# Score matmuls over 32 rows in four row strips instead of 64 rows in two

## What was changed

A score matmul contracts over 32 rows (four heads) instead of 64 (eight heads), in four row strips in turn. A key's copy keeps one head out of four, that is one head in every strip of 32 rows, so there are four copies instead of eight, and `key_slot` writes half as many columns. The number of matmuls, their moving columns (4 * 77 = 308), their stationary columns (128), the order of the parts and the PSUM banks stay as they were. The two groups of a unit, which read the same 64 rows before, now read two different strips.

```diff
-        head_mask = sb("head_mask", [P, HH])
+        head_mask = sb("head_mask", [P, J])
...
-        k_slot = [curs_r[:, at:at + 4 * J * KEYS].rearrange("p (c g j k) -> p c g j k", c=2, g=2, j=J) for at in (2 * T, 0)]
+        k_slot = [curs_r[:, at:at + 2 * J * KEYS].rearrange("p (c j k) -> p c j k", c=2, j=J) for at in (2 * T, 0)]
...
                 for part, k in ((0, k_hi), (1, k_lo)):
-                    nc.gpsimd.tensor_tensor(k_slot[slot][:, part].rearrange("p g j k -> p (g j) k"),
-                                            k[:, one].bitcast(F32).to_broadcast([P, HH, KEYS]),
-                                            head_mask[:, :, None].to_broadcast([P, HH, KEYS]), ALU.mult).then_inc(s_k_slot, 1)
+                    nc.gpsimd.tensor_tensor(k_slot[slot][:, part], k[:, one].bitcast(F32).to_broadcast([P, J, KEYS]),
+                                            head_mask[:, :, None].to_broadcast([P, J, KEYS]), ALU.mult).then_inc(s_k_slot, 1)
...
-            nc.vector.tensor_reduce(head_mask[:], ident[:].rearrange("p (u j d) -> p j u d", u=2, j=HH),
+            nc.vector.tensor_reduce(head_mask[:], ident[:].rearrange("p (u j d) -> p j u d", u=H // J, j=J),
                                     mybir.AxisListType.XY, ALU.add).then_inc(s_mask, 1)
...
-                rows = slice(64 * half, 64 * half + 64)
                 for step, (qp, kp) in enumerate(((0, 1), (1, 0), (0, 0))):
-                    for g in range(2):
-                        last = nc.tensor.matmul(ps_score[:, 2 * half + g, 0:J * KEYS], q_slot[rows, slot, qp],
-                                                k_slot[slot][rows, kp, g].rearrange("p j k -> p (j k)"),
-                                                start=(step == 0), stop=(step == 2))
+                    for g in (2 * half, 2 * half + 1):
+                        rows = slice(32 * g, 32 * g + 32)
+                        last = nc.tensor.matmul(ps_score[:, g, 0:J * KEYS], q_slot[rows, slot, qp],
+                                                k_slot[slot][rows, kp].rearrange("p j k -> p (j k)"),
+                                                start=(step == 0), stop=(step == 2), tile_position=(32 * g, 0))
                 last.then_inc(s_score, 1)
```

## The program it belongs to

```python
# x (16, 128, 128); ctx (16, 77, 128); 16 heads of 8
def xattn(q, k, v, ...):
    qp = split(q @ wq.T + bq, 16)
    kp = split(k @ wk.T + bk, 16)
    vp = split(v @ wv.T + bv, 16)
    score = einsum('bhqd,bhkd->bhqk', qp, kp) / sqrt(8)
    attn = softmax(score, axis=-1)
    val = einsum('bhqk,bhkd->bhqd', attn, vp)
    return merge_heads(val) @ wo.T + bo

x = x + xattn(layernorm(x), ctx, ctx, ...)
x = x + ffn(layernorm(x), ...)    # 4 rounds of a gated mixture of 4 experts, top 2
```

## The kernel as it stood

| | |
|---|---|
| median of 3 runs | 585.84 us (583.17 to 586.4) |
| the profiled execution: its own time, its span | 585.3 us, 583.2 us |
| TensorE matmul busy | 533.5 us (91%) |
| TensorE weight load busy | 439.6 us (75%) |
| VectorE busy | 428.7 us (74%) |
| ScalarE busy | 401.4 us (69%) |
| GpSimd busy | 94.0 us (16%) |
| granted TensorE clock, mean of the span | 0.872 |
| granted clock, 100 to 140 us | 0.50, TensorE busy 36.29 us of 40 |
| granted clock, 235 us to the end | 1.00, TensorE busy 340.78 us of 348 |
| L871, the score matmuls | 192, busy 55.6 us |
| L871, share of the chain that ended last | 8% |

### One profiled run, no edit

One profiled execution on the slowest core, in us unless ns is written; L12 is line 12 of the kernel. 1 busy time (PEld: TensorE's weight loads), 2 busy tenths in 40 slices (PEclk: granted clock), 3 DMA queues, 4 the chain that ended last, 5 costly groups with the idle time before them and its releaser, 6 DMA issues.

```text
span 583.2 us, 8518 instructions
## 1 busy us (share of the span) xinstructions
PE 533.5 (91%) x2800; PEld 439.6 (75%) x2800; DVE 428.7 (74%) x695; ACT 401.4 (69%) x640; POOL 94.0 (16%) x149
## 2 busy tenths in 40 slices
PE   4567979989797899999999999999999999999994
PEld 4346878888686688788778878877878877878883
DVE  5786897777967966776875866777768677696665
ACT  3637766667664676776777777777677677677772
POOL 4783455353421100000000000000000000000000
PEclk9755665555659799999999999999999999999999
DMA  8100000000000030110030030030020003003101
GB/s 248 39 1 1 1 0 1 0 0 0 0 1 2 0 146 0 75 72 2 1 145 0 0 145 0 0 145 0 0 109 36 0 19 126 1 0 146 36 1 36
DMA packets 8219, 22.38 MB, mean 38 GB/s; under 512 B 1211, under 2 KB 6024, under 8 KB 7176
## 3 DMA queue, kind: packets, MB, share of 16 engines
q1 hardware_dynamic: 8200, 22.13, 10.5%
HBM read 20.95 MB, written 1.18 MB: 38 GB/s over the span
## 4 chain that ended last, share of the span: by engine, by line
PE 82%; DVE 8%; issue 3%; ACT 3%; SPq 2%; DMA 1%; ACTq 0%; DVEq 0%
PE ps L816 21%; PE ps L818 20%; PE ps L817 20%; PE ps L882 9%; PE ps L871 8%; PE ps L972 2%; DMA w12s<-in_w 1%; DVE shift L587 1%; PE ps L894 1%; DVE xn L524 1%; ACT q_slot L403 1%; DVE shared L606 1%; DVE stats L513 1%; DVE top L585 1%; SPq L217 0%
## 5 line engine op out<-in xcount | busy, mean ns | idle before, releaser
L719 DVE TENSOR_TENSOR shared_r<-hid_or,shared_r 128x1024 fp32r<-128x1024 f32 x128 | 156.1, 1222 | 71.9 <-ACT shared_r L468 71.1
L465 ACT ACTIVATE hid_or<-ps,b1s 128x1024 f32<-128x1024 f32 x128 | 143.0, 1117 | 94.8 <-PE ps L818 94.8
L468 ACT ACTIVATE shared_r<-hid_or 128x1024 fp32r<-128x1024 f32 x128 | 135.8, 1061 | 4.1
L816 PE MATMUL ps<-shared_r,w_hi 128*128 128x512 f32 x256 | 103.3, 403 | 1.6 <-DVEq L803 0.9
L816 PE MATMUL ps<-curs_r,w_hi 128*128 128x512 f32 x256 | 102.2, 399 | 0.0
L817 PE MATMUL ps<-curs_r,w_lo 128*128 128x512 f32 x256 | 101.9, 398 | 0.0
L818 PE MATMUL ps<-curs_r,w_hi 128*128 128x512 f32 x256 | 101.9, 398 | 0.0
L818 PE MATMUL ps<-shared_r,w_hi 128*128 128x512 f32 x256 | 101.5, 396 | 0.0
L817 PE MATMUL ps<-shared_r,w_lo 128*128 128x512 f32 x256 | 101.5, 396 | 0.0
L871 PE MATMUL ps<-curs_r,q_slot 64*128 64x308 f32 x192 | 55.6, 458 | 18.2 <-ACT q_slot L403 12.4
L395 ACT ACTIVATE shared<-ps,shift 128x77 f32<-128x77 f32 x256 | 57.8, 335 | 16.0 <-DVE shift L587 16.0
(11 more groups left out here) (116 smaller groups left out, 525.3 us busy)
## 6 DMA issues: line engine op xcount, KB each, us to landing
shared<-cw_dram SPq DMA_DIRECT2D x8, 2048.0 KB, 7.1
x_or_y<-in_x SPq DMA_DIRECT2D x4, 256.0 KB, 5.5
w12s<-in_w SPq DMA_DIRECT2D x1, 1024.0 KB, 6.0
out<-xb SPq DMA_DIRECT2D x4, 256.0 KB, 2.5
ctx_all<-in_ctx_t SPq DMA_DIRECT2D x1, 616.0 KB
wqkv<-in_w_qkv SPq DMA_DIRECT2D x1, 192.0 KB
cw_dram<-cw_t SPq DMA_DIRECT2D x8, 16.0 KB, 1.4
wo<-in_w_o SPq DMA_DIRECT2D x1, 64.0 KB, 5.1
```

Source lines behind the costliest of these rows:

```text
L465: nc.scalar.activation(hid[:, c % 2], ps_h[:, c % 2], ACT.Gelu_apprx_tanh, bias=b1s[:, c:c + 1]).then_inc(s_gelu, 1)
L468: nc.scalar.activation(hid_hi[:, c % RING], hid[:, c % 2], ACT.Copy).then_inc(s_hi, 1)
L719: nc.vector.tensor_tensor(hid_lo[:, c % RING], hid[:, c % 2], hid_hi[:, c % RING].bitcast(F32), ALU.subtract).then_inc(s_lo, 1)
L816: nc.tensor.matmul(dst, w_hi, a_lo, start=start, stop=False)
```

## Expected

The prediction took TensorE at the half clock to bound the attention, its score matmuls bound by weight loads. From 586 us it took 19 us (29 less 10) for scores and 2 us for masks: 565 us, range 553 to 584.

## Measured

Faster: a run takes 3.0% less time than it did.

The changed kernel took 568.36 us in the median of 4 runs (567.49 to 569.85) against 586.12 us for the kernel before (583.17 to 588.35): a ratio of 0.9703, 95% interval 0.9653 to 0.9752. Its profiled execution took 567.49 us with a span of 565.4 us, 17.8 us less than the 583.2 us of before. The runs of the kernel before scatter by how much of the attention gets the full clock of TensorE (mean granted clock of a run 0.861 to 0.904); those of the changed kernel hardly do (0.865 to 0.868).

A forecast was written before the change was run, and what follows sets the result against it.

The forecast's parts named there:

- the saving in the scores: Attention scores: three steps of about 0.32 us replace six, saving about 0.9 us a unit, 29 us over 32 units.
- if loads and matmuls of two strips run beside each other, the kernel gets faster: Attention scores: the condition everything hangs on; if a unit's two strips overlap, it saves about 0.9 us.
- deduction of 10 us: Attention: 10 us off the 29 us for full-clock stretches, partly overlapping strips, and waits on ScalarE and VectorE.
- its rival: Attention: strips' loads run serially, pace stays 0.317 us; 590 us with full-clock loss, 583 without; slower by over 0.5%: 0.08.
- The 2 us from the narrower masks at the start: Attention start: two GpSimd mask writes halve before the held 6.45 us `shift` ends, saving about 2.4 us, summed as 2.
- Later stalls of this kind lie off the chain: Attention after the start: later VectorE shifts held up by GpSimd writes were taken as off the chain; no saving counted.

## Afterwards

### Why the prediction was right, and where its terms were off

The forecast was 565 us with a range of 553 to 584 us; measured were 568.4 us. The change made the kernel faster by 3%. The mechanism was the one forecast. That the number came so near is in part luck: the saving in the scores was put 8 us too high, and the deduction from it 5 us too high.

**The main cause: two strips at work beside each other.** In the attention TensorE sets the pace, for the most part at the half clock of 1.2 GHz. Before, the six score matmuls of a unit all used the same 64 rows and took 1.90 us; after, they use two strips of 32 rows and take 1.14 us, and a batch of two units takes 7.62 us instead of 9.16 us. That it is the overlap and not the shorter contraction is shown by the changed kernel with both groups put on one strip: 1.90 us for six again, and 592.1 us instead of 568.4 us. The prediction's step "if loads and matmuls of two strips run beside each other, the kernel gets faster" holds.

**The saving per unit was put too high, because a total was divided by a count.** The prediction took 1.90 / 6 = 0.317 us as the pace of the score matmuls, explained it by their weight loads of 0.327 us, and took three such paces, 0.9 us, off each of 32 units, 29 us. In the trace of the kernel before, a score matmul starts 0.26 us after the last one; 1.90 us is that pace four times, a first step of 0.41 us, and the 0.46 us of the last matmul. The loads, 0.33 us each, overlap one another and don't set this pace; 0.26 us is what the prediction itself gave for 308 columns at 1.2 GHz. No run changed the columns, so that they set the pace is not shown by experiment. With two strips, three steps of 0.26 us go and the first step and the last matmul stay, which makes 1.14 us and a saving of 0.76 us. The batch shows that it all arrived: 9.16 us less twice 0.76 is 7.64 us, and 7.62 us were measured, so no wait on another engine came up behind the shorter scores. From the fifth group of scores to the last there are 27 units, so 27 times 0.76 is 20.5 us. The other five units, counted in full by the prediction, brought little: the first four 0.46 us together, held up at the start as told below, and the last one is part of the 1.6 us that the changed kernel gained behind its last scores.

**The deduction of 10 us was made in one lump; the part that showed is the clock, some 5 us.** The kernel before ran part of its attention at the full clock of 2.4 GHz: 118.3 us from the fifth group of scores to the last, where 13.5 batches of 9.16 us would make 123.7 us. The changed kernel stayed at the half clock up to the end of its scores. 20.5 less 5.4 is 15.1 us, and 15.7 us were measured between the same two points. The prediction named this loss in its rival: the strips don't overlap, the pace stays, and a TensorE "less filled" loses its stretches at the full clock, 590 us. The changed kernel with both groups on one strip is this rival made real, and it took 592.1 us. "Less filled" holds only if it means fewer rows at work and not less busy time: with 32 rows on one strip TensorE was busy 101 of 110 us, at the same pace as a 64-row kernel with the same masks, and its clock stayed at 0.50, while the 64-row kernel had 0.70 there with 95 us busy. Over the runs that is 592.1 us against 576.9 us, and against 585.9 us for the kernel before. So 32 rows in place of 64, taken alone, cost 6 to 15 us through the clock, and the overlap more than pays it back. Why the chip grants 32 rows less clock stays open.

**The 2 us from the narrower masks at the start did not come.** The prediction saw a `shift` of VectorE (the small instruction between the scores' maxima and the exponentials), 6.45 us long, held up until GpSimd's writes were done, and took off what those writes lost. The hold did end 2.9 us earlier, at 41.6 us instead of 44.5 us. But GpSimd's long write of the weights started 1.8 us earlier as well, at 35.77 us (0.8 us of this because the whole attention began that much sooner), and now held the first unit's shift, not only the second's, so the third group of scores started 4.3 us later than before (43.70 against 39.39 us). By the fifth group 0.46 us were left, and these are not the masks' doing. With the narrower masks put alone into the 64-row kernel that group started 1.2 us later than before, at 52.37 us; with the overlapping strips and the wide masks it started at 50.42 us, 0.3 us sooner than in the changed kernel. So in this place the narrower masks cost time. The failed step is that an interval on the chain was shortened in thought with everything around it left where it was.

**"Later stalls of this kind lie off the chain" held only where the scores were slow.** In the kernel before, at the full clock, a shift held up by the mask write until 76.96 us let TensorE wait 1.14 us, and a second wait of this kind made it 2.4 us. With the strips kept and the wide masks put back, the kernel took 572.7 us: in every second batch the shift, stretched to 3.14 us by the wider write, let TensorE wait, 0.26 us for a batch. So the narrower masks carry some 4 us of the gain, but only together with the shorter scores. In the 64-row kernel, compared at the same granted clock, they are worth 1 to 2 us by estimate.

**What the chain of waits misnamed.** In the changed kernel it puts GpSimd's masked keys directly before the scores, with a wait of 0.73 to 0.75 us. With these writes made 1 us longer for a batch, the wait before the scores was still 0.73 to 0.75 us. In the kernel before a group of scores even started at 75.36 us, while the mask write from 74.54 us went on to 76.92 us: by the program's order the keys written there are for the batch after. In the loop over the batches the scores start 0.22 to 0.26 us after the copy of the queries ends, in all these kernels. The copy of the queries is the releaser that fits.

### What to carry to other kernels

Read the pace of a row of overlapping matmuls from the distance of their starts, not from their total divided by their number: the first step and the length of the last one stay whatever the overlap. Where matmuls contract over few rows, spreading them over row strips and PSUM banks shortens the stretch through overlap alone: check that neighbouring products really land on different strips, since fewer rows on one strip bought nothing here and lost the full clock. When an engine that holds up another gets faster, look for what it now holds up instead, and price a shorter transfer or write by the next wait behind it, not by its own length.

### What the runs showed of the hardware

- Matmuls on one strip don't hold up later ones on another strip. Issued strip after strip, three matmuls of one and then three of the other, six took 1.14 us, as in turn. If they started in the order of the program, only the third and the fourth could start together, which makes a step of 0.41 us, three of 0.26 us and a last matmul of 0.46 us, about 1.64 us by estimate. The Trainium skill, "TensorE: Matmul & The Clock Gate", Part 3, The mechanism, says that matmuls start and end strictly in program order. By that rule this kernel would have had these 1.64 us for six; 1.14 us and 568.9 us for the kernel don't bear it out across row strips. Its statement that loads and matmuls of different row groups overlap does agree with the 1.14 us.
- With four strips twelve matmuls took no longer than six with two: the first two units, on all four strips, took 1.16 us together, where the 64-row kernel took 2.56 us.
- A score matmul at the half clock starts 0.26 us after the last one on its strip, over 64 rows and over 32 alike, though its load takes 0.33 us: the loads overlap one another.
- With equal pace and about equal busy time (37.1 us of 40 with 32 rows on one strip, 36.3 us of 40 in the kernel before, both at 0.50), matmuls over 32 rows never brought the attention's clock above 0.50 up to the last scores in the four traces taken, and those over 64 rows did from time to time in both of theirs. This goes with the way the 64-row kernels scatter (575.6 to 589.9 us) and the 32-row ones hardly do (567.5 to 569.9 us with the strips in turn). What exactly the chip goes by was not tried.
- GpSimd's elementwise writes held up a VectorE instruction of eight columns: 0.17 us undisturbed, 6.24 us beside a row of GpSimd writes. In the six traces 52 such shifts took over 1 us, and each ended 0.02 to 0.03 us after a write of masked keys. With these writes 1 us longer for a batch and the strips as they were, the held shifts of the loop took 2.8 to 3.1 us instead of 2.1 us.
